# Degree inverses in PSUM, masks on ScalarE, y in split f16, and PSUM shared out as 4 + 3 + 1

**Profiler page.** One profiled execution on the slowest core, in us unless ns is written; L12 is line 12 of the kernel. 1 busy time (PEld: TensorE's weight loads), 2 busy tenths in 40 slices (PEclk: granted clock), 3 DMA queues, 4 the chain that ended last, 5 costly groups with the idle time before them and its releaser, 6 DMA issues.

```text
span 2145.7 us, 46301 instructions
## 1 busy us (share of the span) xinstructions
PE 1892.5 (88%) x16350; PEld 1306.3 (61%) x16350; DVE 1715.1 (80%) x4086; ACT 1518.6 (71%) x2967; POOL 581.9 (27%) x588
## 2 busy tenths in 40 slices
PE   3478899998999999898999999899999989999866
PEld 2245566675766667575666667576666757666544
DVE  2467797979879797988979797997979798896832
ACT  1448686876968687787868687696868778786732
POOL 0111232324133232324223132413322231422121
PEclk8689999999999999999999999999999999999987
DMA  4024535445454544545463544545454454544430
GB/s 116 1 66 95 125 80 124 91 85 127 93 129 84 130 85 91 118 94 125 85 134 77 120 94 87 125 97 130 81 126 87 92 122 95 121 89 99 104 84 10
DMA packets 671987, 210.05 MB, mean 98 GB/s; under 512 B 634640, under 2 KB 654736, under 8 KB 671760
## 3 DMA queue, kind: packets, MB, share of 16 engines
q1 hardware_dynamic: 671760, 207.09, 44.9%
HBM read 47.62 MB, written 8.39 MB: 26 GB/s over the span
## 4 chain that ended last, share of the span: by engine, by line
PE 48%; DVE 21%; ACT 12%; issue 12%; POOL 4%; SPq 1%; DMA 1%; DVEq 0%; ACTq 0%; POOLq 0%
PE bank L1133 11%; PE psO L1270 6%; PE bank L1189 5%; PE bank L1333 5%; ACT rows L683 4%; DVE rows L952 4%; PE psS L1252 3%; PE bank L1167 3%; PE bank L1207 3%; PE bank L1217 2%; ACT rbuf L622 2%; DVE deg L1003 2%; PE bank L1182 2%; DVE stats L859 2%; ACT th L743 1%
## 5 line engine op out<-in xcount | busy, mean ns | idle before, releaser
L683 ACT ACTIVATE rows<-rows,nbias,escale 128x512 f32<-128x512 f32 x512 | 412.4, 808 | 80.3 <-DVE nbias L959 79.9
L952 DVE CUSTOM_DVE_ANT_0 rows<-psS,mbias 128x512 f32<-128x512 f32 x512 | 338.9, 681 | 7.4 <-PE psS L1252 4.4
L966 DVE TENSOR_TENSOR pieces<-rows,pieces 128x1024 f16<-128x1024 f32 x256 | 323.0, 1262 | 18.1 <-ACT pieces L696 17.2
L696 ACT ACTIVATE pieces<-rows 128x1024 f16<-128x1024 f32 x256 | 269.4, 1053 | 1.3
L1270 PEld LDWEIGHTS psO<-vs,pt 128*128 128x128 f16 x6144 | 218.8, 100 | 43.2 <-issue 20.5
L513 POOL TENSOR_TENSOR vpe<-moments,eps_tile 128x4 f32<-128x4 f32 x80 | 44.1, 551 | 726.2 <-DVE moments L868 726.2
L1252 PE MATMUL psS<-qk 64*128 64x512 f16 x1536 | 206.2, 381 | 37.8 <-DVE smax L952 36.1
L1270 PE MATMUL psO<-vs,pt 128*128 128x64 f16 x6144 | 226.5, 197 | 7.5 <-DVE orow L979 4.8
L1133 PE MATMUL bank<-cols,wqks 128*128 128x512 f16 x768 | 186.4, 387 | 16.5 <-DVE vs L930 12.0
L557 POOL TENSOR_TENSOR th<-th,adjb 128x512 f32<-128x512 f32 x64 | 87.6, 1388 | 389.9 <-ACT th L743 389.9
L540 POOL TENSOR_TENSOR th<-th,adjb 128x512 f32<-128x512 f32 x64 | 101.0, 1597 | 180.7 <-ACT th L713 180.7
(11 more groups left out here) (183 smaller groups left out, 4260.9 us busy)
## 6 DMA issues: line engine op xcount, KB each, us to landing
rbuf<-in_adj_dram SPq DMA_DIRECT2D x16, 1024.0 KB, 6.3
adjb<-in_adj_dram SPq DMA_DIRECT2D x64, 256.0 KB, 3.5
xs<-in_x_dram SPq DMA_DIRECT2D x16, 512.0 KB, 8.4
pt<-pieces SPq DMA_TRANSPOSE x512, 2.8
out_dram<-hb SPq DMA_DIRECT2D x16, 512.0 KB, 3.1
th<-in_L_gnn_W_dram SPq DMA_DIRECT2D x2, 512.0 KB, 5.3
adjb<-in_L_gnn_W_qkv_dram SPq DMA_DIRECT2D x4, 256.0 KB, 6.1
mrow<-in_nodemask_dram SPq DMA_DIRECT2D x16, 64.0 KB, 8.4
```

The lines of the kernel that those rows point to most:

```text
L683: act.activation(rows[:, slot, e, :], rows[:, slot, e, :], ACT.Exp, bias=nbias[:, slot, e:e + 1], scale=escale[:, b.slot, t:t + 1], accum_ ...
L696: act.activation(pieces[:, n % PIECE_SLOTS, 0], rows[:, n % ROW_SLOTS], ACT.Copy).then_inc(high_done, 1)
L952: dve.tensor_tensor_reduce(rows[:, slot, e, :], psS[2 * (k % 2) + e][:], mbias[:, b.slot], 1.0, -3.4e38, ALU.add, ALU.max, smax[:, slot, e ...
L966: dve.tensor_tensor(pieces[:, n % PIECE_SLOTS, 1], rows[:, n % ROW_SLOTS], pieces[:, n % PIECE_SLOTS, 0], ALU.subtract).then_inc(low_done, 1)
```

**Old kernel.**

| | before |
|---|---|
| median of three runs | 2145.03 us (2143.05 to 2146.47) |
| the profiled execution | 2147.39 us, span 2145.7 us |
| TensorE busy | 1892.5 us, 88% |
| VectorE busy | 1715.1 us, 80% |
| ScalarE busy | 1518.6 us, 71% |
| GpSimd busy | 581.9 us, 27% |
| mean granted TensorE clock | 0.961 |
| one batch in the steady part (976.7 to 1099.5 us) | 122.8 us, TensorE busy 115.32, VectorE 106.80, ScalarE 93.72 |
| 1060.0 to 1099.5 us: 39.5 us | TensorE busy 39.50, 377 matmuls |
| 976.7 to 989.2 us: 12.5 us | TensorE busy 9.53, 58 matmuls; VectorE 11.89 |
| sum that starts the degree inverse, PSUM to SBUF, 128x4 from 128x8 (L874) | 146 ns each |
| h2 times a, and its sums (L1016) | 419 ns and 81 ns each, 4 per batch |
| low half of h3 transposed, 128x512 f16 from PSUM (L938) | 686 ns each, 2 per batch |
| diagonals of s (L1021) | 278 ns each, 4 per batch |

**Computes.**

```python
# layer 0: hypergraph convolution, twice (W1, then layer norm, then W2)
H = (adj != 0);  w = adj[0, :]
Dn = where(H @ w > 0, 1 / (H @ w), 0);  Be = where(H.sum(0) > 0, 1 / H.sum(0), 0)
out = Dn[:, None] * (H @ (Be[:, None] * (H.T @ (x @ W.T)))) + b
# layer 1: 8 heads of 64; the mask is the outer product of nodemask
attn = softmax(where(m2, q @ k.T * scale, -big)) * 0.33 + 0.33 * adj + 0.33 * exp(-adj)
x = x + (attn @ v) @ W_out + b_out
# layer 2
y = x @ w;  s = y @ a;  A = tanh((s[:, None] + s[None, :]) / 8) * 8
A = exp(where(A >= 0, A, 0.1 * A)) * adj
out = (A / A.sum(-1)) * adj.sum(-1) @ y
# layer 3
out = relu(concat([x, (adj @ x) / max(adj.sum(-1), 1e-6)]) @ W.T)
```

**Change tried.** The inverse of the node degree keeps its intermediate values in unused columns of the PSUM buffer that holds the degrees. The masks are made by ScalarE straight from the bytes of the node mask, and the split of w moves to ScalarE and GpSimd; both move in the order. y is computed from h2 and the weights, each split into a high and a low f16 half, in three passes; a 257th column gives s, and a product with that column repeated 128 times gives s along the rows. VectorE no longer computes s from h2. The products rotate through 4 buffers, and scores through 3, which are taken head by head; p times v keeps its one. All order strings of ScalarE, VectorE, TensorE, GpSimd and of the transfers are new (one set of them is shown; the three sets are alike). The preparation of weights gains two groups.

```diff
-BANKS = 3
+BANKS = 4
...
-    "B": ("B", tiles("wo", NT, "lnb2_stats") + [("lnb2",), ("h2",), ("sj",), ("sb",)]
-          + tiles("leaky", NT) + tiles("h2t", FD) + tiles("y", NT) + tiles("pair_exp", NT)
+    "B": ("B", tiles("wo", NT, "lnb2_stats") + [("lnb2",), ("h2",)]
+          + tiles("h2t", FD) + tiles("y", NT) + [("sb",)] + tiles("leaky", NT) + tiles("pair_exp", NT)
...
-        "dve": ("VMMIVMMVMMIVLQQMMIKILKFKFKFLQBMBMBIMBBMBILBFBQBMQMQLILFMFFFFMFFMFINBMLFIFMLMMFIFBMBB"
-                "LFIBFFFMMFIFFLBNBBLBBBMMLIBBMMIFBMLFLMFFIMBBMFFNIFFLFFLFFFFFFFNBBBFBBFBBBFFG"),
-        "pe": ("VVSVSSVSJJQJQKJKKSSFFKFQBBPFBBFQSQQPSZPZZFFFSFZPSFFBPPSBBFFBBBBPFFSSBPBBPBFFSFFPSFFS"
-                "FFPBBPFFFFBBFPFFBFBPPBPBFFBBFF"),
+        "dve": ("VMMIVMMVQIMVLQMMMILQIMMKKFKILBFFKMLMIMBMFBLBBIBBBBQMMQLFQFFFFFFMFILNMMIMBBFFLBMBBMIF"
+                "IBLFFMBMBBBLFFFFMFIFLNMBBBIBBBMLMBBIMBMLIFLMFMFFNIBFFBLFFLFFFFFFFFFNFBBFBBBBBBFF"),
+        "pe": ("VVSVSQVSJQJSJQKSJKKBFFZSKFPFBZFSPBQBQSPQPFFFFSZZSFBBFPSBBBFBBFSPFPFSPBBBBPSPFFFFSPFF"
+                "FSFBPFBFFPFBFFBFFPBBPPBFFBBBFF"),
...
+            def mask(b):
+
+                act.wait_ge(mask_in, b.nth(32, 32))
+                if b.before(2).exists():
+                    act.wait_ge(by_dve["max"], b.before(2).nth(2 * PAIR_TILES, 2 * PAIR_TILES))
+                    act.wait_ge(nbias_done, b.before(2).nth(PAIR_TILES, PAIR_TILES))
+                act.activation(mbias[:, b.slot], mrow8[:], ACT.Identity, bias=unmask[:], scale=MASKED).then_inc(mask_done, 1)
+                act.activation(escale[:, b.slot], mcol8[:], ACT.Copy, scale=DIM_HEAD ** -0.5).then_inc(mask_done, 1)
+                act.activation(zscale[:, b.slot], mcol8[:], ACT.Copy, scale=wmix[:, 0:1]).then_inc(mask_done, 1)
+                if b.before(3).exists():
+                    act.wait_ge(by_dve["gz"], b.before(3).nth(4, 4))
+                act.activation(gmask[:, b.index % 3], mcol8[:], ACT.Copy, scale=wmix[:, 1:2]).then_inc(mask_done, 1)
+                act.wait_ge(adj_in, b.nth(32, 32))
+                if b.before().exists():
+                    act.wait_ge(ready["dn"], b.before().nth(1, 1))
+                act.activation(wcol2[:, :, 0], wcol[:], ACT.Copy).then_inc(wcol_done, 1)
...
-                dve.reduce_sum(dsum[:], bank_of(b, "dn")[:, 0:2 * NT].rearrange("p (t c) -> p t c", c=2), AX_X)\
-                    .then_inc(by_dve["dn"], 1)
-                dve.wait_ge(by_dve["dn"], b.nth(1, 1))
-                dve.tensor_scalar(dpos[:], dsum[:], 0.0, None, ALU.is_gt).then_inc(dn_step, 1)
-                dve.tensor_scalar(dinv[:], dsum[:], TINY, None, ALU.max).then_inc(dn_step, 1)
-                dve.wait_ge(dn_step, b.nth(5, 2))
-                dve.reciprocal(dinv[:], dinv[:]).then_inc(dn_step, 1)
-                dve.wait_ge(dn_step, b.nth(5, 3))
-                dve.tensor_tensor(dinv[:], dinv[:], dpos[:], ALU.mult).then_inc(dn_step, 1)
-                dve.wait_ge(dn_step, b.nth(5, 4))
-                dve.tensor_scalar(dinv1[:], dinv[:], wback[:, 0:1], None, ALU.mult).then_inc(dn_step, 1)
+                dve.reduce_sum(total, work[:, 0:2 * NT].rearrange("p (t c) -> p t c", c=2), AX_X).then_inc(dn_step, 1)
+                dve.wait_ge(dn_step, b.nth(4, 1))
+                dve.tensor_scalar(floor, total, TINY, None, ALU.max).then_inc(dn_step, 1)
+                dve.wait_ge(dn_step, b.nth(4, 2))
+                dve.reciprocal(dinv[:], floor).then_inc(dn_step, 1)
+                dve.wait_ge(dn_step, b.nth(4, 3))
+                dve.scalar_tensor_tensor(kept, total, 0.0, dinv[:], ALU.is_gt, ALU.mult).then_inc(dn_step, 1)
+                dve.wait_ge(dn_step, b.nth(4, 4))
+                dve.tensor_scalar(dinv[:], kept, 1.0, None, ALU.mult)
+                dve.tensor_scalar(dinv1[:], kept, wback[:, 0:1], None, ALU.mult).then_inc(by_dve["dn"], 1)
...
+                dve.tensor_scalar(sj8[:, t:t + 1], bank_of(b, "y", t)[:, D:D + 1], wback[:, 6:7], None, ALU.mult)\
+                    .then_inc(by_dve["y"], 1)
...
-                if b.nth(PAIR_TILES, k) >= 2:
-                    pe.wait_ge(by_dve["max"], 2 * (b.nth(PAIR_TILES, k) - 1))
+                first = b.nth(2 * PAIR_TILES, 2 * k)
+                if first >= 2:
+                    pe.wait_ge(by_dve["max"], first - 1)
...
-                        last = pe.matmul(psS[2 * (k % 2) + e][:], qk16[half, 0, i, p, t * P:(t + 1) * P],
+                        last = pe.matmul(psS[(first + e) % 3][:], qk16[half, 0, i, p, t * P:(t + 1) * P],
...
-                pe.matmul(out_, ones[:], th[:, 0, :], start=True, stop=True).then_inc(ready["sb"], 1)
+                split_product(out_, lambda part, f: wrep[:, part, f, :], lambda part, f: cols3[:, part, f, :])\
+                    .then_inc(ready["sb"], 1)
...
-                for f in range(FD):
-                    last = pe.matmul(out_[:, 0:D], hbt[:, f, t * P:(t + 1) * P], wl2[:, f, :],
-                                     start=(f == 0), stop=(f == FD - 1))
-                last.then_inc(ready["y"], 1)
+                split_product(out_[:, 0:D + 1], lambda part, f: cols3[:, part, f, t * P:(t + 1) * P],
+                              lambda part, f: wy[:, part, f, 0:D + 1])\
+                    .then_inc(ready["y"], 1)
```

More of the change, by code:

```diff
@@ L118 @@
     },
     "FAB": {
[L120 to L127, removed]
+        "sp": ("JJJJXTXTTTTTTTTTTTTTTTOOBOO"),
@@ new lines @@
+        "pool": ("KKKKGFFBBBBBFBFOOFOO"),
+        "act": ("VVEVEQHVEJQEHJJQJEEHEEHEFFZFGFEHZFQEEQHEQFEFFFHZBZEBBEFHFEBEBBHBEFBEFHBBBBEFEFHEEHFE"
+                "FFFFEHEEHFEFFBFEBHFBFEEFFHBBBBFOFFOOFFO"),
+        "dve": ("VMMIVMMVQIMVLQMMMILQIMMKKFKILBFFKMLMIMBMFBLBBIBBBBQMMQLFQFFFFFFMFILNMMIMBBFFLBMBBMIF"
+                "IBLFFMBMBBBLFFFFMFIFLNMBBBIBBBMLMBBIMBMLIFLMFMFFNIBFFBLFFLFFFFFFFFFNFBBFBBBBBBFF"),
+        "pe": ("VVSVSQVSJQJSJQKSJKKBFFZSKFPFBZFSPBQBQSPQPFFFFSZZSFBBFPSBBBFBBFSPFPFSPBBBBPSPFFFFSPFF"
+                "FSFBPFBFFPFBFFBFFPBBPPBFFBBBFF"),
@@ L209, in gnn_kernel @@
         w3s = sb("w3s", [P, 2, FD, 2 * D], F16)
-        wmax = sb("wmax", [P, 5, 2])
-        wpow = sb("wpow", [P, 5])
-        wscale = sb("wscale", [P, 5])
+        wmax = sb("wmax", [P, 7, 2])
+        wpow = sb("wpow", [P, 7])
+        wscale = sb("wscale", [P, 7])
         wmix = sb("wmix", [P, 2])
-        wback = sb("wback", [P, 5])
+        wback = sb("wback", [P, 7])
         w2t = sb("w2t", [P, HD, D])
@@ L217, in gnn_kernel @@
         wvo = sb("wvo", [P, 2, FD, D], F16)
-        wl2 = sb("wl2", [P, FD, D])
+        wy = sb("wy", [P, 2, FD, D + 2], F16)
+        wrep = sb("wrep", [P, 2, FD, P], F16)
         b1row = sb("b1row", [P, DH])
@@ L286, in gnn_kernel @@
         bank = [ctx.enter_context(nc.psum_tensor(f"bank{i}", [P, 512], F32)) for i in range(BANKS)]
-        psS = [ctx.enter_context(nc.psum_tensor(f"psS{i}", [P, 512], F32)) for i in range(4)]
+        psS = [ctx.enter_context(nc.psum_tensor(f"psS{i}", [P, 512], F32)) for i in range(3)]
         psO = ctx.enter_context(nc.psum_tensor("psO", [P, 512], F32))
@@ L432, in load_adj @@
                     sp.sem_inc(sp_went, 1)
-                    sp.wait_ge(mask_done, b.before().nth(6, 6))
+                    sp.wait_ge(mask_done, b.before().nth(4, 4))
                     sp.sem_inc(sp_went, 1)
@@ L500, in _ @@
             pool.memset(minus_one[:], -1.0).then_inc(s_const, 1)
+            pool.memset(unmask[:], -MASKED).then_inc(s_const, 1)
             pool.memset(hz[:, :, D:D + 2], 1.0).then_inc(s_const, 1)
@@ L524, in ln_scales @@
                 return scales
+            def mask(b):
+                pool.wait_ge(wcol_done, b.nth(2, 1))
+                pool.tensor_tensor(wcol2[:, :, 1], wcol[:], wcol2[:, :, 0], ALU.subtract).then_inc(wcol_done, 1)
             def h0(b):
@@ L557, in pair_exp @@
                 pool.tensor_tensor(th[:, t, :], th[:, t, :], adjb[:, t, :], ALU.mult).then_inc(pair_done, 1)
-            walk("pool", {("F", "ln0"): ln_scales("ln0", 0), ("F", "h0"): h0, ("B", "gexp"): gexp, ("A", "orow"): olow,
+            walk("pool", {("F", "ln0"): ln_scales("ln0", 0), ("F", "mask"): mask, ("F", "h0"): h0, ("B", "gexp"): gexp, ("A", "orow"): olow,
                              ("F", "ln1"): ln_scales("ln1", 0), ("F", "ln2"): ln_scales("ln2", 0),
@@ L581, in _, with mask @@
             for high, full, group in ((w1s[:, 0], w1full, 0), (wqks[:, 0], qkfull, 1), (wvs[:, 0], vfull, 1),
-                                      (w3s[:, 0], w3full, 2), (wo[:, 0], wofull, 3), (wvo[:, 0], wvofull, 4)):
-                act.wait_ge(s_wscale, 13)
+                                      (w3s[:, 0], w3full, 2), (wo[:, 0], wofull, 3), (wvo[:, 0], wvofull, 4),
+                                      (wy[:, 0, :, 0:D], wfull, 5), (wy[:, 0, :, D:D + 1], wacol[:].unsqueeze(2), 6)):
+                act.wait_ge(s_wscale, 15)
                 act.activation(high, full, ACT.Copy, scale=wscale[:, group:group + 1]).then_inc(s_whigh, 1)
+            def mask(b):
```

(99 more changed lines are left out.)

62 lines of the change are left out of this document (26 added, 36 removed).

**Estimate beforehand.** VectorE was taken to bound some 44 us at each batch change, TensorE the rest. Of 10.6 us per batch leaving the chain, against 13.8 us slack, 5.8 was counted: 93 us over 16 batches, 2052 us, range 1995 to 2110.

**After the run.** Run time went down by 3.8%.

The changed kernel takes 2063.98 us (median of four runs, 2063.51 to 2069.71) against 2145.75 us before; the ratio is 0.9621 (95% interval 0.9595 to 0.9648). That is 82 us, or 5.1 us for each of 16 batches, the first and the last included.

What follows compares the result with a forecast made beforehand.

Steps and rivals of the forecast that it cites:

- some 44 us at each batch change: Steady part: about 80 of a batch's 122.8 us nearly fill TensorE; the other some 44 us follow VectorE.
- full sum of VectorE work that leaves the chain: Batch change: masks, weight copy and degree inverse take 11.6 us off, about 1 us returns, leaving 10.6 us per batch.
- five more ScalarE instructions: Instructions that ScalarE gains by the change; a reason not to count the 10.6 us per batch in full.
- two more evictions: VectorE evictions for the low half of h2, 0.69 us each, against 2.8 us of products that go.
- three score buffers: Scores: a pair can start only when the first head of the pair before is read; lowers the gain, unpriced.
- the forecast's 13.8 us per batch: TensorE slack at the batch change: 7.4 us in a 31.4 us stretch plus 6.4 us in the 12.5 us before.
- mask work: Batch change, between first mask instruction and first row maximum: 4.80 us of VectorE work on the chain.
- the long steps: VectorE's degree inverse: 1.51, 2.01 and 2.12 us shown, on 128x4 numbers in SBUF; in PSUM about 1 us in all.
- The rival: TensorE and VectorE alternate in 16 score tiles, losing 0.7 us each, 11 us per batch: 2155 us; chance of slower 0.08.
- the forecast's bound of 60.0: TensorE's y product: three f16 passes cost no more than the present 60.0 us in all.

**Why the prediction was right, and what it had wrong.**

The main cause: at the batch change TensorE waited for VectorE, and VectorE, in five instructions on 128x4 numbers that lie in SBUF (the cast of the mask, the copy of w and three steps of the inverse), waited for GpSimd. In the kernel before they took 1.1 to 2.1 us in the mean, because they ended only when the GpSimd operation beside them ended. With all five back on VectorE and in SBUF, but at places of the new order where GpSimd is idle, they take 0.16 to 0.23 us, 14 us over the run instead of 132. In the changed kernel two of them are ScalarE's, the three steps of the inverse have an operand in PSUM and stand in a gap of GpSimd, and the time falls from 2146 to 2064 us.

- **What bounds the stretch.** The forecast said that some 44 us at each batch change follow VectorE, with TensorE slack there. It held: with the inverse in PSUM and the masks and the split of w off VectorE put into the kernel before, and nothing else, TensorE did 350 matmuls in 42.7 us where it had done 285, and the time was 2045.3 us.
- **The size.** The forecast was 5.8 us per batch, 2052 us. The time was 2064 us, 5.1 us per batch in the mean of all 16 and 5.7 in the steady part (122.8 to 117.1). That 5.7 comes so close to 5.8 is luck. The forecast's full sum of VectorE work that leaves the chain was 10.6 us per batch, and it was cut to a bit over half by judgement, for five more ScalarE instructions, two more evictions and three score buffers. The runs show two other reasons. One is a new wait on the chain: the softmax bias, 128x2 numbers, took 1.95 us because it now started with a GpSimd operation of 2.06 us. Moved two tasks forward, before that operation, it gave back 28 us: 2036.3 us, and 114.9 us for a steady batch, with the five instructions, the two evictions and the three score buffers all still there. What these three cost was not measured one by one.
- **The slack.** The other reason is that TensorE had less slack than the forecast's 13.8 us per batch. That figure gave the matmuls of the batch change the mean length of those in a full stretch; by its busy time TensorE was idle there for 7.2 us, and 7.5 us over the whole batch. With the bias moved TensorE is idle for 1.25 us of a batch, so little is left to win by freeing VectorE. Of the 4.80 us per batch that the forecast took for mask work, the mask instructions were 4.2.
- **The cause of the long steps was misread.** The forecast put the 1.2 to 2.1 us down to small operands in SBUF and did not name GpSimd. It is the price of the moment. With the inverse put back into SBUF in the changed kernel the time was 2062.2 us, and with the masks and the split of w back on VectorE too, 2066.6 us, both with ratios (0.9626 and 0.9637) within the interval of the whole change (0.9595 to 0.9648). So there are two ways out of the wait: PSUM and ScalarE, which gave 2045 us in the old order, and an order that puts these tasks into gaps of GpSimd, which gave 2067 us together with the new buffers and y. Each alone gives nearly all of the gain or more, so the gain of the changed kernel can't be divided between them.
- **The rival.** It said that with three score buffers TensorE and VectorE would take turns, for 11 us per batch. TensorE's idle time before scores fell from 37.8 to 3.9 us over the run, and VectorE's before the row maximum rose from 7.4 to 24.5 us, 1.1 us per batch. With 3 rotating buffers and 4 for scores the new order took 2235.5 us, so order and buffers go together.
- **y.** Its product went from 60.0 to 50.3 us on TensorE, within the forecast's bound of 60.0, and that of s, which the forecast left out, from 17.7 to 23.3 us. What y in f16 is worth in the whole time was not measured by itself, nor what the new buffers would be worth in the old order.

The Trainium skill, "VectorE: DVE Perf Modes", section "Two Vector instructions with no wait between them", says that an instruction's second input from SBUF, or the one input of an instruction that reads through both ports, is read over an interface shared with GpSimd. The traces agree as far as they go: in the changed kernel the subtraction of two SBUF tensors took 2.01 us where it mostly took 1.22, one-input steps on SBUF waited in the kernel before (2.39 us), and with the inverse alone moved to PSUM its steps (0.16 to 0.21 us) did not wait inside a GpSimd operation of 2.57 us. Which one-input instructions read through both ports no trace here shows.

**What to carry to other kernels.**

A tiny instruction that lasts microseconds was a wait here, each time: add start and length, and look which engine's operation ends at that moment. Where VectorE is on the chain and GpSimd works beside it, place VectorE's instructions on SBUF in GpSimd's gaps, or give them an operand in PSUM or another engine; one placement of 128x2 numbers was worth 28 of 2064 us here. After a new order look for the next such instruction, since the same GpSimd operation can catch another one. And before pricing the work that leaves a chain, take from the profile how long the engine that is to gain is idle at all: here 7.5 us per batch.

**What was not expected of the hardware.**

Not every VectorE instruction waits for GpSimd: a reciprocal on 128x4 numbers in SBUF took 0.18 us at 1014.83 us in the kernel before, inside GpSimd's 2.36 us operation, between two steps that waited 1.51 and 2.00 us. Nor does every GpSimd operation hold VectorE: in the first batch of that kernel the last two steps of the inverse, in SBUF, ran inside GpSimd's 128x4 power and took 0.16 and 0.23 us. GpSimd first, then VectorE:

```profile
66.75 1.03 POOL L516 TENSOR_TENSOR rstd<-vpe,half_power 128x4 f32<-128x4 f32 x1
...
66.94 0.16 DVE L882 TENSOR_TENSOR dinv<-dinv,dpos 128x4 f32<-128x4 f32 x1
67.14 0.23 DVE L884 TENSOR_SCALAR dinv<-dinv,wback 128x4 f32<-128x4 f32 x1
```

And GpSimd waits in turn: in the changed kernel this power took 2.14 us where it mostly took 1.02 when a VectorE subtraction of two SBUF tensors (1.22 us) started with it. The Trainium skill, "Advanced Engine Details and Errata", section "VectorE Performance Modes", says that GpSimd's instructions and VectorE's two-port ones block each other, as VectorE's second SBUF port is shared with GpSimd. The traces agree that either engine can be the one that waits; which mode an instruction ran in they do not show.
